# GpSimd waits for a chunk's gathers to land before it issues the next chunk's

### What does this kernel compute?

```python
h_fwd = h @ W_forward.T                      # per node
h_rev = h @ W_reverse.T
messages = h_fwd[src] * direction[:, 0:1] + h_rev[src] * direction[:, 1:2]   # per edge
scores = jnp.einsum('ef,hf->eh', messages, attn_forward[0])
scores = jax.nn.leaky_relu(scores, negative_slope=0.2)
exp_scores = jnp.exp(scores - scores.max(axis=0, keepdims=True))
sum_exp = jax.ops.segment_sum(exp_scores, dst, num_segments=N)
norm = exp_scores / (sum_exp[dst] + 1e-10)
outs = [jax.ops.segment_sum(messages * norm[:, hd:hd + 1], dst, num_segments=N) for hd in range(H)]
```

### What does the change do?

One wait is added in GpSimd's step of the edge stage. Ahead of chunk c's gathers it waits until the other buffer's count of landed gathers covers all of chunk c-1.

```diff
                 def step(c, s, it, _):
                     pool.wait_ge(index_ready[s], 16 * (it + 1))
                     after(pool, msg_ready, c - RING + 1)
+                    after(pool, gathered[1 - s], 16 * (K * (it + s)))
                     settle(pool, turns)
                     begun = EARLY_SETS if isinstance(c, int) and c == EARLY else 0
                     gather(pool, s, range(begun, K_LAST if final(c) else K), gathered[s])
```

### What did one profiled run look like?

How to read it: one execution, slowest core, us unless ns; L and a number is a source line. 1 busy time by engine, 2 the same in 40 slices (tenths; PEclk the granted TensorE clock), 3 DMA queues, 4 the chain that set the end, 5 groups by cost and what they waited for, 6 DMA issues and landing times.

```text
span 2698.0 us, 30086 instructions
## 1 busy us (share of the span) xinstructions
PE 1123.0 (42%) x6713; PEld 1045.7 (39%) x6714; DVE 1280.1 (47%) x3334; ACT 353.6 (13%) x1023; POOL 1781.1 (66%) x1910
## 2 busy tenths in 40 slices
PE   7222322232322332232322332232225669999980
PEld 6222322222322332232222222222225558888870
DVE  6534434434434434434434434434436866666657
ACT  3000000000000000000000000000003534344435
POOL 3777777777777777777777777777773663333326
PEclk8566666665666566665666666666665559999995
DMA  6222222222222222222222222222221586655558
GB/s 191 57 57 55 56 54 56 55 56 54 56 55 56 54 56 55 56 54 56 55 56 54 56 56 55 56 54 56 55 57 43 175 253 196 205 199 187 194 168 270
DMA packets 162093, 249.05 MB, mean 92 GB/s; under 512 B 48423, under 2 KB 103784, under 8 KB 161797
## 3 DMA queue, kind: packets, MB, share of 16 engines
q0 software_dynamic: 59712, 134.70, 20.9%
q1 hardware_dynamic: 102340, 113.91, 13.7%
HBM read 210.65 MB, written 38.69 MB: 92 GB/s over the span
## 4 chain that ended last, share of the span: by engine, by line
POOL 44%; issue 24%; DVE 13%; DMA 7%; DVEq 5%; PE 4%; ACT 1%; SPq 1%; POOLq 0%; ACTq 0%
POOL rows L233 44%; DMA rows<-node_table,index 4%; DVEq L1481 3%; DVE p_part L818 2%; DVE p_y L1704 1%; PE p_y L1649 1%; PE p_h L1639 1%; DVE second L1684 1%; DVE hid_t L1676 1%; DVE shared L810 1%; DVE back L1689 1%; DMA out<-shared 1%; DMA node_table<-rows 1%; DVEq L733 1%; ACT staged L1076 1%
## 5 line engine op out<-in xcount | busy, mean ns | idle before, releaser
L233 POOL DMA_INDIRECT rows<-node_table,index x1563 | 1476.1, 944 | 543.5 <-issue 500.2
L742 PE MATMUL p_win<-hot_ex,msg 128*65 128x128 f32 x3136 | 569.9, 367 | 1403.8 <-DVE hot_ex L850 1403.8
L742 PEld LDWEIGHTS p_win<-hot_ex,msg 128*65 128x65 f32 x3136 | 548.1, 199 | 1425.5 <-issue 1425.5
L815 DVE TENSOR_TENSOR rows<-rows,p_attr 128x1088 f32<-128x1088 f32 x98 | 126.2, 1288 | 1089.4 <-DMA rows<-node_table,index 1089.4
L1490 POOL DMA_INDIRECT expert_rows<-ys,back x104 | 102.0, 981 | 268.8 <-DVE ys L1709 194.2
L775 ACT ACTIVATE p_ex<-score,neg_shift 128x64 f32<-128x64 f32 x98 | 31.1, 318 | 1620.2 <-DVE score L835 1620.2
L850 DVE TENSOR_TENSOR hot_ex<-hot,p_ex 128x2048 f32<-128x2048 f32 x98 | 223.1, 2276 | 0.0
L1639 PE MATMUL p_h<-xt,shared 128*128 128x128 f32 x1664 | 212.6, 282 | 6.3 <-ACT xt L1581 6.1
L1639 PEld LDWEIGHTS p_h<-xt,shared 128*128 128x128 f32 x1664 | 200.4, 195 | 30.8 <-ACT xt L1581 28.2
L1649 PE MATMUL p_y<-shared,hid_t 128*128 x832 | 200.1, 384 | 4.0 <-DVE hid_t L1676 3.2
L1649 PEld LDWEIGHTS p_y<-shared,hid_t 128*128 128x128 f32 x832 | 152.1, 193 | 21.4 <-issue 4.6
(11 more groups left out here) (251 smaller groups left out, 1154.6 us busy)
## 6 DMA issues: line engine op xcount, KB each, us to landing
shared<-in_w SPq DMA_DIRECT2D x120, 512.0 KB, 4.4
rows<-node_table,index POOLq DMA_INDIRECT x1563, 2.6
xs<-dispatched SPq DMA_DIRECT2D x104, 129.5 KB, 3.4
shared<-expert_rows SPq DMA_DIRECT2D x12, 896.0 KB, 7.9
token_rows<-in_x SPq DMA_DIRECT2D x7, 768.0 KB, 9.0
out<-shared SPq DMA_DIRECT2D x6, 896.0 KB, 7.6
node_table<-rows SPq DMA_DIRECT2D x7, 408.0 KB, 2.9
dispatched<-pad_row SPq DMA_DIRECT2D x17, 129.5 KB
```

The source lines that it names most:

```text
L233: pool.indirect_dma_start(out=rows[:, s, k, :], out_offset=None, in_=table, in_offset=bass.IndirectOffsetOnAxis(ap=index[:, s, k:k + 1], a ...
L742: last = pe.matmul(psum[0:MSG, u * HEADS * W:(u + 1) * HEADS * W], msg[:, k, :], weighted[:, k, :, :].rearrange("p h w -> p (h w)"), start ...
L815: dve.tensor_tensor(rows[:, s, :, 0:COLS], rows[:, s, :, 0:COLS], attr_p[:, 0, :].unsqueeze(2).broadcast_to([P, K, COLS]), ALU.mult)\
```

### How fast was the old version?

| | before |
|---|---|
| median of three runs | 2700.04 us |
| profiled execution, its own time | 2699.73 us |
| span of its profile | 2698.0 us |
| GpSimd (POOL) busy | 1781.1 us (66%) |
| VectorE (DVE) busy | 1280.1 us (47%) |
| TensorE (PE) busy | 1123.0 us (42%) |
| ScalarE (ACT) busy | 353.6 us (13%) |
| gathers: first and last start | 60.9 us, 2036.3 us |
| VectorE idle ahead of a chunk, until gathers landed | 1089.4 us, 98 times |

### What was predicted before the run?

GpSimd's issuing of gathers was taken to bound the edge stage. A loss of 2.2 to 2.5 us per chunk, paid 96 times, made 211 to 240 us more, so 2914 us was predicted, range 2865 to 2950 us.

### What happened to the run time?

Run time went up by 7.5%.

The changed kernel takes 2902.36 us against 2700.79 us before, timed side by side on the same chips: a ratio of 1.0748, 95% interval 1.0737 to 1.0760, or 201.6 us more. It is slower, as forecast; 2914 us was predicted.

The account below looks back on a forecast made before the run.

Parts of the forecast that it names:

- GpSimd bounds the stage and nothing gives the loss back: Edge stage: GpSimd's gather issuing sets the pace; buffers, indices and VectorE have slack of several us per chunk, recovering nothing.
- paid 96 times, ahead of chunks 2 to 97: Edge stage: the stop costs time ahead of these chunks only, 211 to 240 us in all; chunk 1 began early.
- The price of one: At a chunk's end: gather distance grows from 1.25 to about 3.45 us, at worst 3.75: 2.2 to 2.5 us per chunk.
- The two bounds: Limiting cases for the edge stage's stop: 3.75 us between gathers at worst, or a loss of only 160 us.
- The upper one: At a chunk's end, at worst: 2.9 us until VectorE begins plus 0.85 us restart, 3.75 us between gathers; 240 us in all.
- The lower bound: At a chunk's end: the release partly overlaps and costs 0.3 us instead of 0.85 us, so the loss is 160 us.
- The feared reversal: Edge stage: a drained queue makes a chunk's 15 other gathers each 0.15 us quicker, leaving 2700 us; faster by over 0.2%: 0.01.

### Why was the prediction right, and which terms were a little too long?

**The main cause.** GpSimd's issuing of gathers sets the pace of the edge stage, and the added wait holds it at a chunk's end until the last gather has landed and it has restarted. Two gathers that used to start 1.25 us apart start 3.34 us apart: 2.56 us until the gather has landed, 0.78 us until the next begins. The difference, 2.1 us, is paid 96 times and makes some 202 us; the measured loss is 201.6 us (2902.36 against 2700.79). The idle time ahead of the gathers grew by 202.6 us (543.5 to 746.1), and VectorE's wait for landed rows by 201.4 us (1089.4 to 1290.8).

**That GpSimd bounds the stage and nothing gives the loss back: right.** With the same wait moved behind the first gather of the chunk the kernel lost 91.6 us (a ratio of 1.0341, 1.0324 to 1.0359), and behind the first two gathers nothing (1.0003, 0.9993 to 1.0012). Doubling the stops, with a second in the middle of each chunk, doubled the loss to 404.9 us (one run, whose own trace shows 193 stops of 2.40 us). So the loss is neither in the wait as such nor in what happens at a chunk's end; it is the part of the 3.34 us that no issuing covers.

**That it is paid 96 times, ahead of chunks 2 to 97: right.** The waits after the change list exactly 96 for landed gathers. Chunk 1's first eight gathers are issued early, so some 10 us of issuing stood between chunk 0's last gather and the wait ahead of chunk 1's others, and that one cost nothing.

**The price of one, put at 2.2 to 2.5 us: right in kind, 5 to 19% too high.** It measured 2.10 us. The prediction had added two distances: 2.63 us from the last gather's start until VectorE begins on the rows, and 0.85 us of restart, less the usual 1.25 us; 96 times that 2.23 us is 214 us, which gives the 2914 us. The first held some of VectorE's own start after the landing: in the chunk shown the landing is at 2.56 us and VectorE starts at 2.68 us. The second was borrowed from an indirect DMA in the expert stage, where 0.85 us holds; in the edge stage the restart is 0.78 us after landed gathers and, in a kernel where GpSimd waited for VectorE's first operation on the chunk, 0.79 us after VectorE's end. Each term was about 0.07 us too long. Together that is 2.23 against 2.10 us, and 96 times the 0.13 us is about the 12 us between 2914 and 2902 us.

**The two bounds: neither case came.** The upper one took 2.9 us until the rows are used when no gather follows. That distance was read at the very last chunk, where it is 2.88 us after the change too. At the other chunks' ends nothing follows either now, and the distance did not move: over chunks 2 to 96 it averages 2.67 us before and after. So it is not the missing gather behind it that makes the last chunk late. There the transfer itself lands later, 2.87 us after its start in the kernel before and 2.86 us in the kernel after; why was not tried. The lower bound took a restart of 0.3 us, partly overlapped; it was 0.78 us in full.

**The feared reversal, gathers that become quicker with an emptied queue and pay for the stop: it did not happen.** A gather took 944 ns before and after, and the spacing behind the first gather of a chunk stayed at 1.25 us.

The Trainium skill, in "DMA: Bandwidth & Descriptors", section "Anatomy of one DMA — SWDGE (gpsimd) path", gives a DMA issued by GpSimd about 2.0 us fixed plus its bytes over 436e3 per us; for 128 rows of 136 four-byte numbers, 69,632 bytes, that makes an estimate of 2.16 us. The trace has 2.56 us from the start of GpSimd's instruction to the landing, 0.4 us longer than that. All gathers here have the same size, so no run shows how much of it is fixed.

### What carries over to other kernels?

An engine that sets the pace by issuing transfers should not wait for its own last transfer. The cost of such a wait was the flight of one transfer plus the engine's restart, less the issuing that covers it: 1.25 us for the transfer waited for, and 1.25 us for each one issued between it and the wait. Here that is 3.34 - 1.25 = 2.1 us with none in between, 3.34 - 2.50 = 0.84 us with one, and nothing with two, as 3.75 us is more than 3.34. When a wait is needed, put enough issues between it and what it waits for to cover flight and restart, and read the flight and the restart from the chain of the engine itself, not from the start of another engine that waits for the same data.

### What did the runs show of the hardware?

In the edge stage GpSimd needs about 0.78 us from the landing of a gather, or 0.79 us from the end of the VectorE operation it waits for, to the start of its next gather. The indirect DMA of the expert stage started 0.85 us after VectorE's end (2301.63 to 2302.48). The gap between two gathers that follow each other without such a wait is only 0.30 us, at a chunk's end of the kernel before too, where the same small increment stands between them (1010.37 and 1011.62). Part of the restart may thus be hidden behind the gather before where GpSimd does not stop; no run takes the 0.78 us apart, so this is not shown.

The gathers run into a hitch at a fixed count: the 114th and every 112th after it start late, 13 times in every kernel here, whatever the waits are. Where no wait stands just ahead they have about 2.2 us idle ahead in place of 0.30 us (2.13 to 2.21 in the kernel before). With the wait just ahead of them, in the kernel with one gather in front of it, the idle was 3.8 to 3.9 us: the hitch did not overlap with the stop but came on top of it, and 0.8 us longer. That made this kernel some 10 us slower than 96 ordinary stops would have. What the hitch is was not tried.
